# A linear-attention state kept in 32 columns instead of 128, and table work moved ahead of the key features on VectorE

## The chip, the cores and the metric

The kernel runs on one core of one Trainium2 chip. Its time is the device time of one execution in microseconds (us). Inside the core, five engines work side by side, each through its own list of instructions in order: TensorE (PE in the profile, its weight loader PEld), VectorE (DVE), ScalarE (ACT), GpSimd (POOL) and SyncE (SP, which here only starts DMAs). They meet through semaphores alone: an instruction may wait until a semaphore has reached a count, and may raise one when it is done. TensorE's products land in PSUM, in eight banks of 512 float32 columns for each of 128 partitions.

## The reference, cut to what matters

The input x is 16 batches of 512 tokens with 128 features. Around two sub-blocks stands an AdaLN frame, with shift, scale and gate of each computed from a condition vector:

```python
h = _layernorm(x) * (1 + ca) + sa
x = x + ga * attention(h)
h = _layernorm(x) * (1 + cb) + sb
x = x + gb * ffn(h)
```

In the attention, a gate sends each token to 2 of 8 experts. The copies of the tokens are sorted by batch and expert, at most 256 for each pair of the two, and every pair is a sequence of its own. Expert weights give k and v, a shared weight gives q, and q and k then go through a feature map (two small products, multiplied). There are 8 heads with 16 features each. Linear attention without a softmax runs over each sequence:

```python
def step(Sst, qkv):                       # a chunk of the sequence, every head for itself
    attn  = einsum('bihd,bjhd->bhij', qb, kb) * causal
    intra = einsum('bhij,bjhe->bihe', attn, vb)
    inter = einsum('bihd,bhde->bihe', qb, Sst)          # Sst: 16 x 16 per head
    Sst   = Sst + einsum('bjhd,bjhe->bhde', kb, vb)
    return (Sst, intra + inter)
```

The results go back to their tokens, are weighted by the gate, normalized per head and multiplied with an output weight. The ffn is a linear layer, a SwiGLU, a mixture of 8 experts with 4 per token beside a shared expert, a linear layer and a second SwiGLU.

## The kernel before, in words

There are three parts. Up to about 118 us the tokens are normalized and routed, and their rows are scattered into DRAM in the order of batch and expert (`routed_rows`). Up to about 700 us the attention runs over these rows. Then the experts of the second sub-block run to the end. The change lies in the second part, except for one small instruction in the first.

**Blocks and slots.** The sorted rows are cut into 152 blocks of 128 rows, in three groups of 4, 6 and 6 batches (40, 56 and 56 blocks); every expert's rows begin a block of their own within a group. A loop `for n in ITERATIONS` runs from -6 to 151, and each engine's function has such a loop, with the order of one turn written out by hand. One turn is called a slot. Several blocks are under way at once: in slot n TensorE attends for block n, makes the scores of block n+1, the state product of n+2 and the keys and values of n+5. Even and odd slots differ in that work on pairs of blocks is done in one of them.

**A slot on TensorE**, in order:
- `scores(n+1)`, L1451: 8 products k times q in tiles of 32 rows by 128 columns, for the two heads (even and odd) of each of four strips of 32 partitions. They go to the four PSUM banks `wide`.
- `attend(n)`, L1511: 8 products of v with the masked scores in tiles of 128 rows by 32 columns, into bank 2.
- `states(n+2)`, L1495: one product, masked k features times v, 128 rows of output (all features of all heads of k) by 128 columns (those of v), into bank 1.
- `keys_values(n+5)`, L1426: one product of 384 columns, k twice and v, with the weight of the block's expert.
- in even slots `turn` (L1413, four transposes of loaded rows); in odd ones `turn_outputs` (L1440, two transposes of `oTs`) and `turn_k` (L1433, two).
- in some slots products for tables and for the second sub-block's input.
- `carried(n+1)`, L1503: the summed state (stationary) times the masked q, one 128x128 product, which begins the sums in bank 2 that `attend(n+1)` adds to in the next slot.

The profile counts each product of float32 twice, so 8 products are 16 instructions and one is 2.

**A slot on VectorE** (L1585 to L1598), in order: `mask_scores(n+1)` (L1553, causal mask and sequence ends, all scores of a block in one instruction of 1024 columns), `mask_q(n+2)` (L1578), `k_features(n+5)` (L1546, the two halves of the feature map multiplied), `mask_states(n+2)` (L1563, the state product times `headm`, which is 1 in the 16x16 squares where k and v are of the same head and 0 elsewhere), `sum_state(n+2)` (L1571, old state times `carry` plus this product), then `late_tables` (L438), `post_freed` and `post_dve`. `carry` is 0 or 1 per block: a sequence either goes on or begins anew. `late_tables` makes in small parts, one per slot, what groups 2 and 3 need later: which experts the tokens chose, counts, row numbers for the scatters, and per block the expert, the sequence ends and the masks; later also the gate's weights. `post_*` is the work that brings attended rows back to their tokens and prepares the second sub-block; it begins at slot 78.

**ScalarE** copies from PSUM: `oTs` (L1351, after `attend` of an odd slot), the masked k (L1344), the first k half and v (L1323, L1326, which wait for L1426 and are waited for by L1546), the turned rows (L1316), k split into even and odd heads (`kx`, L1334), and output rows (L1358). **GpSimd** waits in every slot for the masked scores (`s_a`) and then issues indirect DMAs: scatters of later groups' rows (L261) and gathers of attended rows (L921). SyncE loads the sorted rows two blocks at a time and stores the attended ones.

**What sets the order around the change.** Only the written order on each engine and the semaphores. The state goes around this ring: `states(m)` waits for the masked k of block m, for v, and (`s_sh`) for `mask_states(m-1)`, since the PSUM area is one; `mask_states(m)` waits for the product (`s_st`); `sum_state(m)` waits for it and for `attend(m-4)`, whose state buffer it takes; `carried(m+1)` waits for the sum (`s_sm`), for the masked q and for every second copy `oTs`. `sm`, `qm`, `km` and `kf` have four buffers each inside `hq`, `sh` has two. `scores(n)` waits for `mask_scores(n-1)`, since `wide` is one buffer.

Of the kernel before, what the change touches and what calls it, by code (L numbers as in the profile page):

```python
# [5 lines left out]
ALU = mybir.AluOpType  # L6
# [8 lines left out]
P = 128  # L15
D = 128
# [9 lines left out]
DK = 16  # L26
# [26 lines left out]
def adaln_block(nc, x, gate_wT, q_w, k_w, v_wT, fmT, norm_c, o_wT, lin0, lin0_b, s1w1, s1b1, s1w2, s1b2, fgateT,  # L53
                ew1, ew3, ew2, shw1, shw3, shw2, lin1, lin1_b, s2w1, s2b1, s2w2, s2b2, cT, wmod, out):
    ctx = ExitStack()
    with ctx:
# [24 lines left out]
        headm = sb("headm", [P, P])  # L81
        parity = sb("parity", [P, 2])
        reach = sb("reach", [P, 2, P])
        column = sb("column", [P, P])
# [629 lines left out]
        def routing_vector(dve):  # L714
# [68 lines left out]
            for i in range(NB + 1):  # L783
# [27 lines left out]
                elif i == COUNT + 2:  # L811
                    bound_gates()
                    dve.sem_inc(s_bound, 1)
                    for par in range(2):
                        link(dve.tensor_reduce(parity[:, par:par + 1],
                                               headm[:, :].rearrange("p (h r) -> p h r", r=2 * DK)[:, :, par * DK],
                                               AX.X, ALU.add))
                elif i == COUNT + 3:
                    segments(dve, 0, 0)
# [393 lines left out]
        att = tb("att", [P, 2, 4, 2 * P])  # L1213
        sh = tb("sh", [P, 2, P])
        kf, km, qm, sm = (hq[:, 4 * i:4 * i + 4, 0:D] for i in range(4))
        assert NT * B0[1] >= 16
# [183 lines left out]
        def attention_tensor(pe):  # L1400
# [88 lines left out]
            def states(m):  # L1489
                if m:  # L1490
                    pe.wait_ge(s_sh, m)
                pe.wait_ge(s_kf, min(m + 3, NBK))
                pe.wait_ge(s_km, m + 1)
                pe.wait_ge(s_ve, m + 1)
                pe.matmul(bank[1][:, 3 * P:4 * P], km[:, m % 4, :], vx[:, m % 6, :, 0:DK], start=True,  # L1495
                          stop=True).then_inc(s_st, 1)

            def carried(n):
                if n >= 2:
                    pe.wait_ge(s_oc, n // 2)  # L1500
                pe.wait_ge(s_sm, n)
                pe.wait_ge(s_qm, n + 1)
                pe.matmul(bank[2][:, n % 2 * P:(n % 2 + 1) * P], sm[:, (n + 3) % 4, :], qm[:, n % 4, :],  # L1503
                          start=(n % 2 == 0), stop=True, skip_group_check=True)

# [34 lines left out]
        def attention_vector(dve):  # L1540
# [18 lines left out]
            def mask_states(m):  # L1559
                dve.wait_ge(s_st, m + 1)  # L1560
                if m >= 2:
                    dve.wait_ge(s_sm, m - 1)
                dve.tensor_tensor(sh[:, m % 2, :], bank[1][:, 3 * P:4 * P], headm[:, :],  # L1563
                                  ALU.mult).then_inc(s_sh, 1)

# [19 lines left out]
            for n in ITERATIONS:  # L1585
# [3 lines left out]
                if is_block(n + 2):  # L1589
                    mask_q(n + 2)  # L1590
                if is_block(n + 5):
                    k_features(n + 5)
                if is_block(n + 2):
                    mask_states(n + 2)
                    sum_state(n + 2)
                late_tables(dve, n)
                post_freed(dve, n)
# [267 lines left out]
```

## Time and profile before

| | |
|---|---|
| time, median of 3 runs | 1166.22 us (1163.61 to 1167.88) |
| the profiled execution | 1162.11 us, of which the span of its instructions 1160.4 us |
| TensorE's granted clock, mean over the span | 0.971 |
| busy share: TensorE, its weight loader | 89%, 65% |
| VectorE, ScalarE, GpSimd | 78%, 55%, 44% |
| the chain that ended last | TensorE 56%, VectorE 23%, ScalarE 9%, "issue" 6% |

Busy shares are averages over three unlike parts. A matmul's busy time is modelled: products overlap in the pipeline, so the sum of single durations on TensorE is more than the time that passes. The chain goes back from the last instruction, at each step to what released it or to the instruction before it on its engine; "issue" is time for which the profile shows no releaser. In the rows below, `x` is a number of instructions, a form is written as output, `<-`, input, each as partitions x elements, and what stands in square brackets or after a bar is the engine's idle time before the instruction and what ended it. `hq` is the store in which `kf`, `km`, `qm` and `sm` lie, so several operations have it for a name.

### The profile page before, as it was taken

How to read it: one execution, taken by the hardware profiler on the slowest of the kernel's cores; microseconds unless marked ns; L12 is line 12 of the kernel's file. 1: busy time of each engine (PE TensorE's matmuls, PEld its weight loads, DVE VectorE, ACT ScalarE, POOL GpSimd, SP SyncE). 2: the span in 40 equal slices, each digit the busy share in tenths (PEclk: the TensorE clock that was granted, in tenths of full speed). 3: DMA queues.
4: the chain of work that ended last, by engine and by line, in shares of the span. 5: the costliest groups of instructions: out<-in, count | busy, mean ns of one | idle time of the engine just before them, and what ended most of it. 6: DMA issues, size and time to landing. Idle time of an engine off the chain costs nothing.

```text
span 1160.4 us, 26189 instructions
## 1 busy us (share of the span) xinstructions
PE 1031.6 (89%) x8982; PEld 757.3 (65%) x8982; DVE 902.8 (78%) x2107; ACT 640.8 (55%) x1575; POOL 512.3 (44%) x477
## 2 busy tenths in 40 slices
PE   6778788799998889999998988979998899899997
PEld 4555555566675566667665766747775677677774
DVE  7876667799985568877788777898888887877765
ACT  2444334455554456666565655746666666465564
POOL 2173244403334542322212227858886554366552
PEclk9988899999998899999999999999999999899999
DMA  9997233323333332222222124331633043115230
GB/s 299 334 398 121 69 111 113 110 75 100 110 105 92 93 98 75 71 73 67 72 70 66 55 83 124 93 103 35 172 103 95 17 136 101 54 46 150 82 92 19
DMA packets 87057, 124.17 MB, mean 107 GB/s; under 512 B 11280, under 2 KB 70160, under 8 KB 82832
## 3 DMA queue, kind: packets, MB, share of 16 engines
q1 hardware_dynamic: 76688, 97.30, 28.6%
q0 software_dynamic: 10240, 25.18, 7.8%
q8 instruction: 77, 1.26, 0.5%
q14 instruction: 52, 0.43, 0.1%
HBM read 71.32 MB, written 51.13 MB: 106 GB/s over the span
## 4 chain that ended last, share of the span: by engine, by line
PE 56%; DVE 23%; ACT 9%; issue 6%; another core or an unknown queue 4%; DMA 0%; DVEq 0%; POOL 0%; SPq 0%; ACTq 0%; POOLq 0%
PE wide L1451 8%; PE bank L1426 7%; PE bank L1511 6%; PE bank L1713 5%; PE wide L1703 5%; PE bank L1703 5%; DVE epp L1789 4%; PE bank L1495 4%; DVE kvw L1796 3%; PE bank L1503 2%; PE bank L1440 2%; PE bank L1413 2%; DVE att L1553 2%; ACT epp L1764 1%
## 5 line engine op out<-in xcount | busy, mean ns | idle before, releaser
L1666 POOL TENSOR_TENSOR kvw<-kvw,hq 128x512 f32<-128x512 f32 x128 | 171.3, 1338 | 149.2 <-ACT kvw L1756 148.9
L261 POOL DMA_INDIRECT routed_rows<-hq,idxs x128 | 129.5, 1012 | 238.6 <-DVE att L1553 108.2
L921 POOL DMA_INDIRECT gst<-attended_rows,idxs x128 | 136.9, 1069 | 207.7 <-DVE att L1553 106.6
L1553 DVE SCALAR_TENSOR_TENSOR att<-reach,endrel,wide 128x1024 f32<-128x1024 f32 x152 | 194.5, 1280 | 39.1 <-PE wide L1451 21.3
L1789 DVE TENSOR_TENSOR epp<-kvw,epp 128x512 fp32r<-128x512 f32 x160 | 144.3, 902 | 77.8 <-ACT epp L1764 75.5
L1713 PE MATMUL bank<-epp,w2p 128*128 128x512 f32 x480 | 161.2, 445 | 12.5 <-DVE epp L1789 12.5
L1764 ACT ACTIVATE epp<-kvw 128x512 fp32r<-128x512 f32 x160 | 100.8, 630 | 96.3 <-DVE kvw L1796 95.8
L1703 PE MATMUL bank<-hp,w1p 128*128 128x512 f32 x480 | 138.4, 397 | 0.0
L1703 PE MATMUL wide<-hp,w3p 128*128 128x512 f32 x480 | 137.4, 395 | 0.0
L1426 PE MATMUL bank<-kvw,turned 128*128 x304 | 131.0, 513 | 3.9 <-ACT turned L1316 1.6
L1451 PE MATMUL wide<-turned,kx 32*128 32x128 f32 x2432 | 113.6, 299 | 18.9 <-DVE att L1553 13.0
L1756 ACT ACTIVATE kvw<-bank 128x512 f32<-128x512 f32 x160 | 94.7, 592 | 58.1 <-PE wide L1703 57.2
L1713 PEld LDWEIGHTS bank<-epp,w2p 128*128 128x128 f32 x480 | 87.5, 191 | 52.5 <-issue 20.8
L1451 PEld LDWEIGHTS wide<-turned,kx 32*128 32x128 f32 x2432 | 84.8, 188 | 39.6 <-issue 22.9
L1796 DVE TENSOR_TENSOR kvw<-wide,kvw 128x512 f32<-128x512 f32 x160 | 109.0, 681 | 0.4 <-POOL kvw L1666 0.4
L1511 PE MATMUL bank<-att,vx 128*32 128x128 f32 x2432 | 103.9, 281 | 5.1 <-issue 4.6
L1703 PEld LDWEIGHTS bank<-hp,w1p 128*128 128x128 f32 x480 | 90.9, 190 | 21.7 <-issue 0.7
L1703 PEld LDWEIGHTS wide<-hp,w3p 128*128 128x128 f32 x480 | 91.0, 190 | 20.2
L1323 ACT ACTIVATE k1s<-bank 128x128 f32<-128x128 f32 x152 | 41.7, 275 | 111.1 <-PE bank L1426 94.0
L1351 ACT ACTIVATE oTs<-bank 128x256 f32<-128x256 f32 x76 | 29.2, 385 | 127.1 <-PE bank L1511 83.7
L1546 DVE TENSOR_TENSOR hq<-bank,k1s 128x128 f32<-128x128 f32 x152 | 43.8, 288 | 66.7 <-ACT vx L1326 41.3
L1495 PE MATMUL bank<-vx,hq 128*128 128x128 f32 x304 | 76.1, 332 | 1.3 <-DVE hq L1546 0.5
(264 smaller groups left out, 1851.5 us busy)
## 6 DMA issues: line engine op xcount, KB each, us to landing
hq<-weight_rows SPq DMA_DIRECT2D x16, 2048.0 KB
rows<-routed_rows SPq DMA_DIRECT2D x76, 256.0 KB
routed_rows<-zero SPq DMA_DIRECT2D x2, 7168.0 KB
attended_rows<-ob SPq DMA_DIRECT2D x76, 128.0 KB
routed_rows<-zero SPq DMA_DIRECT2D x1, 5120.0 KB, 20.1
out<-fin SPq DMA_DIRECT2D x16, 256.0 KB, 2.4
routed_rows<-hq,idxs POOLq DMA_INDIRECT x128
gst<-attended_rows,idxs POOLq DMA_INDIRECT x128
```

The source lines that it names most:

```text
L261: pool.indirect_dma_start(hs[s], bass.IndirectOffsetOnAxis(idxs[:, t, k:k + 1], 0), hq[:, t, :], None, bounds_check=BLOCKS[s] * P - 1, oob ...
L921: pool.indirect_dma_start(gst[:, u, k, :], None, orow[s], bass.IndirectOffsetOnAxis(idxs[:, t, k % TOPA:k % TOPA + 1], 0), bounds_check=BL ...
L1426: pe.matmul(bank[1][:, 0:KV], turned[:, n // 2 % 3, 0, n % 2, :], kvw[:, bass.ds(w, KV)], start=True, stop=True).then_inc(s_kv, 1)
L1451: mm = pe.matmul(wide[:, p, par * P:(par + 1) * P], kx[r, n // 2 % 2, par, a * P:(a + 1) * P], turned[r, n // 2 % 3, 1, a, :], start=True, ...
L1495: pe.matmul(bank[1][:, 3 * P:4 * P], km[:, m % 4, :], vx[:, m % 6, :, 0:DK], start=True, stop=True).then_inc(s_st, 1)
L1511: mm = pe.matmul(bank[2][32 * p:32 * p + 32, n % 2 * P:(n % 2 + 1) * P], v[:, (4 * p + par) * DK:(4 * p + par + 2) * DK], att[:, n % 2, p, ...
L1553: dve.scalar_tensor_tensor(out=att[:, n % 2, :, :], in0=reach[:, :, :].rearrange("p a c -> p (a c)").unsqueeze(1) .to_broadcast([P, 4, 2 * ...
L1666: pool.tensor_tensor(g, g, rows_of(1 - b % 2, n, n + 1), ALU.mult).then_inc(s_eu, 1)
L1703: mm = pe.matmul(ps[:, :], w[:, wk, n, :], hp[:, b % 2, hk, :], start=(wk + hk == 0), stop=(hk == 1))
L1713: mm = pe.matmul(bank[0][:, :], w2p[:, wk, n, :], epp[:, k % RING, hk, :], start=(n + wk + hk == 0), stop=(n == NU - 1 and hk == 1))
L1789: dve.tensor_tensor(epp[:, (k - 1) % RING, 1, :], ep[:, (k - 1) % RING, :], epp[:, (k - 1) % RING, 0, :], ALU.subtract).then_inc(s_el, 1)
L1796: dve.tensor_tensor(ep[:, k % RING, :], up_bank[k % RING][:, :], eg[:, k % RING, :], ALU.mult).then_inc(s_ep, 1)
```

## The change

The state of a block becomes narrow. A strip of 32 partitions holds two heads of k; of the 128 columns of v it needs only the 32 of the same two heads. So `states` becomes four products, one per strip, each with 32 columns of the strip's k as the stationary side and the 32 columns of v of its two heads as the moving one, into the strip's 32 partitions and the same 32 columns of bank 1. `sh` and `sm` hold 32 columns instead of 128. The mask for them is `pairm`, made once in the routing part from `parity` (1 for the partitions of even or of odd heads). `carried` becomes four products as well: for each strip the 32x32 square of the state times the strip's masked q, into the strip's partitions of bank 2. The semaphore of `states` is raised by the last of its four; all waits keep their counts.

On VectorE the call of `late_tables` moves from behind `sum_state` to between `mask_q` and `k_features`. No other engine's order changes.

```diff
@@ -80,6 +80,7 @@
         ident = sb("ident", [P, P])
         headm = sb("headm", [P, P])
         parity = sb("parity", [P, 2])
+        pairm = sb("pairm", [P, 2, DK])
         reach = sb("reach", [P, 2, P])
         column = sb("column", [P, P])
         eslot = sb("eslot", [P, E])
@@ -815,6 +816,7 @@
                         link(dve.tensor_reduce(parity[:, par:par + 1],
                                                headm[:, :].rearrange("p (h r) -> p h r", r=2 * DK)[:, :, par * DK],
                                                AX.X, ALU.add))
+                    link(dve.tensor_copy(pairm[:, :, :], parity[:, :].unsqueeze(2).to_broadcast([P, 2, DK])))
                 elif i == COUNT + 3:
                     segments(dve, 0, 0)
                     segments(dve, 0, 1)
@@ -1211,8 +1213,9 @@
         turned = tb("turned", [P, 3, 2, 2, P])
         kx = tb("kx", [P, 2, 2, 2 * P])
         att = tb("att", [P, 2, 4, 2 * P])
-        sh = tb("sh", [P, 2, P])
-        kf, km, qm, sm = (hq[:, 4 * i:4 * i + 4, 0:D] for i in range(4))
+        sh = tb("sh", [P, 2, 2 * DK])
+        kf, km, qm = (hq[:, 4 * i:4 * i + 4, 0:D] for i in range(3))
+        sm = hq[:, 12:16, 0:2 * DK]
         assert NT * B0[1] >= 16
         oTs = tb("oTs", [P, 2 * P])
         ob = tb("ob", [P, 2, 2, D])
@@ -1492,16 +1495,21 @@
                 pe.wait_ge(s_kf, min(m + 3, NBK))
                 pe.wait_ge(s_km, m + 1)
                 pe.wait_ge(s_ve, m + 1)
-                pe.matmul(bank[1][:, 3 * P:4 * P], km[:, m % 4, :], vx[:, m % 6, :, 0:DK], start=True,
-                          stop=True).then_inc(s_st, 1)
+                for p in range(4):
+                    mm = pe.matmul(bank[1][32 * p:32 * p + 32, 3 * P:3 * P + 2 * DK],
+                                   km[:, m % 4, 32 * p:32 * p + 32], vx[:, m % 6, 2 * p:2 * p + 2, 0:DK],
+                                   start=True, stop=True)
+                mm.then_inc(s_st, 1)
 
             def carried(n):
                 if n >= 2:
                     pe.wait_ge(s_oc, n // 2)
                 pe.wait_ge(s_sm, n)
                 pe.wait_ge(s_qm, n + 1)
-                pe.matmul(bank[2][:, n % 2 * P:(n % 2 + 1) * P], sm[:, (n + 3) % 4, :], qm[:, n % 4, :],
-                          start=(n % 2 == 0), stop=True, skip_group_check=True)
+                for p in range(4):
+                    r = slice(32 * p, 32 * p + 32)
+                    pe.matmul(bank[2][r, n % 2 * P:(n % 2 + 1) * P], sm[r, (n + 3) % 4, :], qm[r, n % 4, :],
+                              start=(n % 2 == 0), stop=True, skip_group_check=True)
 
             def attend(n):
                 pe.wait_ge(s_a, n + 1)
@@ -1560,8 +1568,8 @@
                 dve.wait_ge(s_st, m + 1)
                 if m >= 2:
                     dve.wait_ge(s_sm, m - 1)
-                dve.tensor_tensor(sh[:, m % 2, :], bank[1][:, 3 * P:4 * P], headm[:, :],
-                                  ALU.mult).then_inc(s_sh, 1)
+                dve.tensor_tensor(sh[:, m % 2, :], bank[1][:, 3 * P:3 * P + 2 * DK],
+                                  pairm[:, :, :].rearrange("p a d -> p (a d)"), ALU.mult).then_inc(s_sh, 1)
 
             def sum_state(n):
                 dve.wait_ge(s_sh, n + 1)
@@ -1588,12 +1596,12 @@
                     mask_scores(n + 1)
                 if is_block(n + 2):
                     mask_q(n + 2)
+                late_tables(dve, n)
                 if is_block(n + 5):
                     k_features(n + 5)
                 if is_block(n + 2):
                     mask_states(n + 2)
                     sum_state(n + 2)
-                late_tables(dve, n)
                 post_freed(dve, n)
                 post_dve(dve, n)
         ph.close()
```

## Rows read from the trace of the kernel before

**Rows 1.** The page's busy line: busy us, share of the span, instructions.

```profile
PE 1031.6 (89%) x8982; PEld 757.3 (65%) x8982; DVE 902.8 (78%) x2107; ACT 640.8 (55%) x1575; POOL 512.3 (44%) x477
```

**Rows 2.** Windows: us, busy us (instructions) by engine, PEclk, DMA share, GB/s.

```profile
264.00:316.00 52.00, 50.66 (x677) 35.62 (x677) 49.66 (x104) 27.56 (x88) 15.55 (x16) 1.00 0.35 103
```

**Rows 3.** Chain of waits, one packed slot: start us, us, what.

```profile
320.57 0.66 PE wide L1451 x16
321.23 0.57 PE bank L1511 x16
321.80 0.42 PE bank L1495 x2
322.22 0.65 PE bank L1426 x2
322.87 0.44 PE bank L1413 x4
323.30 0.22 PE bank L1503 x2
```

**Rows 4.** Lines by form, PEld: busy us, mean ns, idle before.

```profile
L1511 PEld LDWEIGHTS bank<-att,vx 128*32 128x32 f32 x2432 | 59.2, 109 | 27.0 <-issue 8.6 <-DVE att L1553 0.6
...
L1495 PEld LDWEIGHTS bank<-vx,hq 128*128 128x128 f32 x304 | 46.3, 192 | 33.6 <-issue 30.6 <-DVE sh L1563 2.1 <-DVE hq L1546 0.9
```

**Rows 5.** Lines by form, VectorE, 118 to 700 us.

```profile
L1571 DVE SCALAR_TENSOR_TENSOR hq<-hq,carry,sh 128x128 f32<-128x128 f32 x152 | 56.0, 368 | 5.4
...
L1563 DVE TENSOR_TENSOR sh<-bank,headm 128x128 f32<-128x128 f32 x152 | 42.6, 281 | 1.4 <-remote 1.4
...
L384 DVE TENSOR_TENSOR work<-wfull,choice 128x672 f32<-128x672 f32 x8 | 6.8, 848 | 0.0
...
L1070 DVE COPY logit<-bank 128x32 f32<-128x32 f32 x6 | 1.1, 184 | 0.0
...
L1094 DVE SCALAR_TENSOR_TENSOR tmp<-tmp,var 128x32 f32<-128x32 f32 x3 | 0.6, 193 | 0.1
```

**Rows 6.** Timeline of VectorE: start us, us, instruction, [idle before].

```profile
273.90 1.28 DVE L1553 SCALAR_TENSOR_TENSOR att<-reach,endrel,wide 128x1024 f32<-128x1024 f32 x1
275.10 0.35 DVE L1578 SCALAR_TENSOR_TENSOR hq<-column,erel,turned 128x128 f32<-128x128 f32 x1
...
277.09 1.28 DVE L1553 SCALAR_TENSOR_TENSOR att<-reach,endrel,wide 128x1024 f32<-128x1024 f32 x1
```

**Rows 7.** Timeline of the weight loader, the load of L1495.

```profile
276.68 0.30 PEld L1495 LDWEIGHTS bank<-vx,hq 128*128 128x128 f32 x2 [0.20 <-issue]
```

**Rows 8.** Waits, 118 to 700 us: total us, times, longest us.

```profile
PEld bank L1440 <- ACT oTs L1351: 51.8, 50, 2.6
...
DVE hq L1546 <- ACT vx L1326: 41.3, 49, 3.1
...
PE wide L1451 <- DVE att L1553: 13.0, 22, 2.5
```

**Rows 9.** Timeline of GpSimd, three indirect DMAs.

```profile
269.36 0.97 POOL L261 DMA_INDIRECT routed_rows<-hq,idxs  x1 [2.21 <-DVE att L1553]
272.78 0.97 POOL L261 DMA_INDIRECT routed_rows<-hq,idxs  x1 [2.45 <-DVE att L1553]
...
279.14 0.97 POOL L261 DMA_INDIRECT routed_rows<-hq,idxs  x1 [2.21 <-DVE att L1553]
```

**Rows 10.** Timeline of ScalarE, two copies oTs.

```profile
274.21 0.38 ACT L1351 ACTIVATE oTs<-bank 128x256 f32<-128x256 f32 x1 [1.91 <-PE bank L1511]
...
280.57 0.38 ACT L1351 ACTIVATE oTs<-bank 128x256 f32<-128x256 f32 x1 [1.68 <-PE bank L1511]
```

**Rows 11.** Chain of waits, 268 to 273 us.

```profile
268.93 1.53 PE wide L1451 x16
...
270.72 1.29 DVE att L1553
```

## The prediction, made before the change was run

> **What bounds the kernel now.** I read the page's busy line first, then the stretches of the middle part, then the chain of waits inside it, then who waits for whom. The busy line has TensorE at 89% and VectorE at 78% of the span [rows 1]; a share says little here, because the kernel has three parts and the change touches nearly only the second, the 152 attention blocks that run from about 131 to 700 us, some 3.7 us each. In one stretch of it, where VectorE makes table parts, TensorE is busy for 50.66 and VectorE for 49.66 of 52.00 us [rows 2]: both are full, so the chain has to say which one is late. The reader is to see in a packed slot of the chain that it runs through TensorE alone, line after line: 0.66 + 0.57 + 0.42 + 0.65 + 0.44 + 0.22 = 2.96 us [rows 3]. No slot of this kind can be shorter unless one of these six numbers falls.
>
> The same rows price something that the change touches. L1503 and L1495 are both one 128x128 product with 128 columns (two instructions each), yet one takes 0.22 us and the other 0.42 [rows 3]: the second follows L1511, which uses another tile shape. The 16 instructions of L1451 and of L1511 go four side by side, so four steps of 0.11 us would be 0.44; they take 0.66 and 0.57. A change of tile shape so costs 0.20 us into 128*128, 0.22 into 32*128 and 0.13 into 128*32. The weight loader shows it too: it sat idle for 0.20 us before L1495, released by nothing [rows 7].
>
> In other slots something else holds TensorE. It waited for VectorE's masked scores 22 times, 13.0 us in all; before L1440 it waited for ScalarE's copy oTs 50 times, 51.8 us [rows 8]. That copy starts when attend (L1511) is reported done, and this report hangs on GpSimd: its indirect DMAs started at 272.78 and 279.14 us and the copies at 274.21 and 280.57, both 1.43 us later [rows 9, 10], though the products themselves were packed. GpSimd starts each DMA after VectorE's masked scores.
>
> **The change part by part.** All sums are against the profiled execution, 1162.11 us (span 1160.4); the median of the three runs shown is 1166.22, 4.1 us above it, and I carry this over at the end.
>
> *State product (L1495).* One product becomes four of shape 128*32 with 32 moving columns, right behind L1511 of the same shape. The shape change in front goes (-0.20 us) and one appears in front of L1426 (+0.20). Two steps of 0.11 us remain as steps of narrower products: from a quarter (0.06 for both, as 32 columns are a quarter of 128) to as now, if the weight loads set the step. A load of 32 columns has 109 ns against 192 for 128 [rows 4], so neither end is excluded: -0.16 to 0.
>
> *Carried product (L1503).* One product becomes four of shape 32*32, which no row shows. The steps stay 2 x 0.11, as the moving side keeps 128 columns. Going into the shape is new: I take 0.13, the price into the other shape with 32-column loads; the bounds are 0 and the 0.22 of L1451. Leaving it into L1451 I leave at 0.22, since each of the three places where the shape changes in a packed slot pays; the other bound is no change at all, -0.22 (a rival below).
>
> The page "TensorEngine Tiling (Array Packing)" of the Trainium skill says under "Key Properties" that going from one tiling mode to another drains the engine, while another tile of the same mode does not; by it 32*32 next to 32*128 is such a change, and the sum would be the one I make.
>
> Together a slot whose limit is TensorE changes by -0.03 to +0.13 us. I take +0.02, near the lower end, because the four narrow loads can lie side by side as those of L1511 do. 102 slots do not wait at L1440: 102 x 0.02 = +2.0 us (-3 to +13). In the 50 that do, what TensorE saves ahead of L1440 only lengthens that wait, and the 0.13 at L1503 lies behind it: 50 x 0.13 = +6.5 us.
>
> *VectorE's two state operations.* L1563 takes 281 ns on average and L1571 368; operations with 32 elements take 184 (from PSUM) and 193 (the same two-step kind) [rows 5]. So each slot loses 0.10 + 0.17 = 0.27 us of VectorE's time, 41 us over 152 blocks. Nearly all lies beside TensorE. Only where TensorE waits for VectorE does it count: 13.0 us in 22 waits, 0.59 on average. VectorE falls behind over one to three slots before such a wait, so 0.27 to 0.8 us of lead is regained. I take 9 of the 13 us (3 if table work eats the lead, 13 if all goes): -9.0 us.
>
> *Table parts moved.* No instruction is added or dropped and no DMA is among them; their waits are for counts, end products and exponents made one or more slots before. Queued behind them on VectorE are now L1546, L1563 and L1571 of the same slot, and behind those TensorE's state and key products and ScalarE's mask_k. In a full slot a part takes 848 ns [rows 5], and VectorE's period is 3.19 us (273.90 to 277.09), with the masked scores through at 275.18 and the masked q beginning at 275.10 [rows 6]. With the part in between, the masked states would be through about 0.25 + 0.85 + 0.25 + 0.10 = 1.45 us after 275.18, so at 276.63; the product that needs them began at 276.68 [rows 7] and would begin some 0.11 earlier. The cover is used up to within 0.1 us: without it, each of some 24 such slots (three kinds of eight instructions, of which one row stands) would pay up to 0.1 us. Where VectorE stands idle before L1546 for ScalarE's vx (49 times, 41.3 us [rows 8]), the part now fills the gap, and TensorE gets the next masked scores sooner. That gain is already within the 9.0 us: it cannot exceed what TensorE waits for VectorE. What is late next is the pair GpSimd to oTs, which no edit touches.
>
> *The mask pairm.* One operation of about 0.2 us in the routing part (184 ns for 32 elements [rows 5]), 0 to 0.2 on the path; I count 0.
>
> Sum: +2.0 + 6.5 - 9.0 = -0.5 us, so 1161.6 for the profiled kind and 1165.7 beside the median; I say 1165. With each term at its ends, 1158 to 1173 is the forecast's own range.
>
> **Rivals.** *No shape change between L1503 and L1451.* Both would use 32-row tiles. Then 0.22 us more go in each slot that TensorE sets, about 90 of 152: -20 us, 1145. For it: the row strips are the same. Against it: L1451, L1511 and L1495 each pay, and rows show no pair of shapes that does not.
>
> *Slower: the report of the scores falls behind GpSimd's DMA.* At 268.93 us L1451 stood for 1.53 us in the chain, where a packed slot has 0.66, and VectorE began the next masked scores only at 270.72 [rows 11]; GpSimd's DMA had started at 269.36 [rows 9], 0.50 us behind the beginning of the scores. Where the scores began more than that ahead of the DMA they were reported 0.7 us sooner. The longer L1503 pushes the scores later by 0.13, and a faster VectorE starts the DMA earlier. If this decides in 18 more slots, at 0.75 us each, it costs 13.5 us: 1179. It decides from the point where scores begin less than half a microsecond before GpSimd starts. Against it: in the packed stretches without GpSimd it cannot happen.
>
> *Slower by far: the four row tiles of L1503 go one after the other*, because all write one PSUM bank (L1451's four write four banks). Eight steps of 0.11 instead of two are +0.66 us in some 150 slots, +99 us: 1264. For it: no row has several row tiles in one bank. Against it: L1511 writes one bank from four column tiles, to four separate groups of partitions, at 0.11 a step, and the new tiles too have separate partitions. "TensorEngine Tiling (Array Packing)" says under "Gotcha 1: PSUM Pressure" that different row tiles can't use one PSUM bank at the same time, which is this rival.
>
> *The move does nothing*, as VectorE is full in the table slots whatever the order, and only 3 us of the 13 come back: +5.5 us, 1171.
>
> **How the numbers follow.** 0.5% is 5.8 us; a smaller difference can hardly be told from none. Forecast 0.45 (faster 0.08, same 0.32, slower 0.05); no shape change 0.24, faster; GpSimd 0.20, slower; one bank 0.04, slower; the move without effect 0.07 (same 0.06, slower 0.01). So faster 0.32, same 0.38, slower 0.30. Of the two larger cases on either side the range takes in most: 1146 to 1181, leaving out half of the first rival and all of the one-bank case, about 0.16.
>
> **What would show it.** In a packed slot the chain should have no 0.42 at the state product, about 0.75 to 0.85 at L1426 and 0.35 at the carried product; 0.44 at L1451 instead of 0.66 would be the first rival, 0.9 at the carried product the one-bank case. The two VectorE operations should stand at some 184 and 200 ns; if either stays above 250, the 9.0 us are too many. TensorE's waits for masked scores should fall from 13.0 towards 4 us, and those for oTs rise above 51.8; more pieces of L1451 over 1.2 us would be GpSimd's case. The forecast is wrong if the time leaves 1158 to 1173, and its reasons are wrong if the wait for oTs falls.

## The result: 17 us slower

The changed kernel took 1181.4 us (median of 10 runs, 1172.87 to 1189.04), the kernel before 1164.92 us (median of 10, 1155.69 to 1170.12). The ratio is 1.0146, with a 95% interval of 1.0104 to 1.0188: 12 to 22 us slower, where 1165 was forecast and 1146 to 1181 given as the range. Runs of either kernel differ by some 15 us, so single profiles are read below for where time goes, and ratios for how much.

The profiled execution took 1175.47 us (span 1173.7), 13.4 us more than the one before. From the first masked scores to the last (starts of the 152 instructions of `mask_scores`) 577.1 us pass instead of 564.7, so nearly all lies in the attention part. A slot is counted below from the start of one block's masked scores to that of the next: slots 0 to 24 take 103.2 instead of 94.6 us, 24 to 50 take 84.1 instead of 85.4, 50 to 78 take 110.4 instead of 107.0, the later ones 279.4 instead of 277.7.

In the changed kernel `carried` is L1511, `states` L1499, `scores` L1454, `attend` L1519, `keys_values` L1429, `turn_outputs` L1443, `turn` L1416, `mask_scores` L1561. Its busy line, against [rows 1]:

```profile
PE 1039.4 (89%) x10806; PEld 743.2 (63%) x10806; DVE 874.3 (74%) x2108; ACT 642.5 (55%) x1575; POOL 511.8 (44%) x477
```

VectorE does 28 us less, TensorE has 1824 more instructions at the same share. The chain of waits of the changed kernel in one even slot, against [rows 3] (columns: start us, us, what):

```profile
326.53 0.66 PE wide L1454 x16
327.19 0.57 PE bank L1519 x16
327.76 0.10 PE bank L1499 x7
327.86 0.03 issue
327.88 0.91 PE bank L1429 x2
328.79 0.44 PE bank L1416 x4
329.23 0.35 PE bank L1511 x8
...
330.81 0.06 PE bank L1499 x8
330.87 0.84 PE bank L1429 x2
```

The 0.42 of the state product has become 0.06 to 0.13, the 0.65 behind it 0.84 to 0.91, the carried product 0.35 instead of 0.22, the scores still 0.66. The slot takes 3.06 us instead of 2.96, and with the last two lines, those of the next slot, it would be 2.92. VectorE's two operations, against [rows 5] (lines by form, 118 to 715 us):

```profile
L1579 DVE SCALAR_TENSOR_TENSOR hq<-hq,carry,sh 128x32 f32<-128x32 f32 x152 | 38.7, 254 | 5.8 <-DVE sh L1571 0.5
L1571 DVE TENSOR_TENSOR sh<-bank,pairm 128x32 f32<-128x32 f32 x152 | 27.4, 181 | 2.1 <-remote 2.0
```

Now who waits for whom (118 to 720 us; us in total, times, longest; `remote` is a release that the profile can't place), first in the kernel before, beside [rows 8], then in the changed one:

```profile
DVE att L1553 <- PE wide L1451: 21.3, 38, 2.6
...
PEld bank L1440 <- issue: 10.3, 27, 2.7
DVE att L1553 <- remote: 8.7, 4, 2.4
```

```profile
DVE att L1561 <- PE wide L1454: 44.2, 59, 2.3
...
PEld bank L1443 <- ACT oTs L1354: 36.6, 51, 3.6
...
DVE att L1561 <- remote: 27.5, 14, 4.7
PEld bank L1443 <- issue: 25.5, 27, 3.0
...
PE bank L1429 <- issue: 10.4, 35, 0.5
...
PE wide L1454 <- DVE att L1561: 8.9, 14, 2.1
```

TensorE's waits for masked scores fell from 13.0 to 8.9 us. VectorE's waits for the scores rose from 21.3 + 8.7 to 44.2 + 27.5. The load for L1443 waited 36.6 + 25.5 = 62.1 us, as before (51.8 + 10.3 = 62.1). A new wait of 10.4 us stands before the keys' product, in 35 blocks, with no releaser.

The chain of 131 to 712 us by line says the same in shares of these 581 us; the kernel before, then the changed one:

```profile
by line: PE wide L1451 15.3%; PE bank L1426 12.9%; PE bank L1511 12.5%; another core or an unknown queue 7.8%; PE bank L1495 7.5%; issue 7.4%; PE bank L1503 4.1%; PE bank L1440 3.8%; DVE att L1553 3.4%; PE bank L1413 3.2%; PE bank L1433 2.3
```

```profile
by line: PE bank L1429 18.8%; PE wide L1454 15.5%; PE bank L1519 13.8%; issue 9.0%; PE bank L1511 7.4%; another core or an unknown queue 6.6%; PE bank L1416 4.4%; PE bank L1443 3.6%; PE bank L1436 2.5%; PE bank L1499 2.2%; DVE att L1561 1.8
```

State and keys' products together hold 7.5 + 12.9 = 20.4% before and 2.2 + 18.8 = 21.0% after: what leaves the chain at the one stands at the other. The carried product holds 4.1% before and 7.4% after, 24 and 43 us. Masked scores fall from 3.4 to 1.8%, 9 us. A share of the chain is no price yet; that is for the experiments.

### The profile page after: what moved, and what is told of

Read it like the earlier page. It is cut to its first block, busy times and chain, and to the rows that moved or that the text cites. A ratio compares the mean times of both kernels' runs of the same rounds, so it can differ in the third digit from the quotient of the medians.

```text
span 1173.7 us, 29883 instructions
## 1 busy us (share of the span) xinstructions
PE 1039.4 (89%) x10806; PEld 743.2 (63%) x10806; DVE 874.3 (74%) x2108; ACT 642.5 (55%) x1575; POOL 511.8 (44%) x477
## 4 chain that ended last, share of the span: by engine, by line
PE 60%; DVE 21%; ACT 7%; issue 7%; another core or an unknown queue 4%; DMA 0%; DVEq 0%; POOL 0%; SPq 0%; ACTq 0%; POOLq 0%
PE bank L1429 10%; PE wide L1454 8%; PE bank L1519 7%; PE bank L1721 5%; PE wide L1711 5%; PE bank L1711 5%; DVE epp L1797 4%; PE bank L1511 4%; DVE kvw L1804 3%; PE bank L1416 2%; PE bank L1443 2%; ACT epp L1772 1%; PE bank L1436 1%; PE bank L1499 1%
## 5 line engine op out<-in xcount | busy, mean ns | idle before, releaser
L1561 DVE SCALAR_TENSOR_TENSOR att<-reach,endrel,wide 128x1024 f32<-128x1024 f32 x152 | 194.4, 1279 | 73.2 <-PE wide L1454 44.2
L1429 PE MATMUL bank<-kvw,turned 128*128 x304 | 143.3, 554 | 13.8 <-issue 10.4
L1454 PE MATMUL wide<-turned,kx 32*128 32x128 f32 x2432 | 115.5, 301 | 10.2 <-DVE att L1561 8.9
L1721 PEld LDWEIGHTS bank<-epp,w2p 128*128 128x128 f32 x480 | 88.4, 193 | 46.7 <-issue 21.9
L1454 PEld LDWEIGHTS wide<-turned,kx 32*128 32x128 f32 x2432 | 86.0, 189 | 43.3 <-issue 40.6
L1519 PE MATMUL bank<-att,vx 128*32 128x128 f32 x2432 | 105.0, 285 | 4.1 <-issue 3.7
L1711 PEld LDWEIGHTS wide<-hp,w3p 128*128 128x128 f32 x480 | 91.4, 190 | 20.4
L1519 PEld LDWEIGHTS bank<-att,vx 128*32 128x32 f32 x2432 | 60.1, 110 | 25.4 <-issue 6.9
```

The costliest lines, as they stand in the source:

```text
L1429: pe.matmul(bank[1][:, 0:KV], turned[:, n // 2 % 3, 0, n % 2, :], kvw[:, bass.ds(w, KV)], start=True, stop=True).then_inc(s_kv, 1)
L1454: mm = pe.matmul(wide[:, p, par * P:(par + 1) * P], kx[r, n // 2 % 2, par, a * P:(a + 1) * P], turned[r, n // 2 % 3, 1, a, :], start=True, ...
L1519: mm = pe.matmul(bank[2][32 * p:32 * p + 32, n % 2 * P:(n % 2 + 1) * P], v[:, (4 * p + par) * DK:(4 * p + par + 2) * DK], att[:, n % 2, p, ...
L1561: dve.scalar_tensor_tensor(out=att[:, n % 2, :, :], in0=reach[:, :, :].rearrange("p a c -> p (a c)").unsqueeze(1) .to_broadcast([P, 4, 2 * ...
L1711: mm = pe.matmul(ps[:, :], w[:, wk, n, :], hp[:, b % 2, hk, :], start=(wk + hk == 0), stop=(hk == 1))
L1721: mm = pe.matmul(bank[0][:, :], w2p[:, wk, n, :], epp[:, k % RING, hk, :], start=(n + wk + hk == 0), stop=(n == NU - 1 and hk == 1))
```

## The experiments

Each ratio is against the kernel before on the same chip, with its 95% interval; 0.001 is 1.2 us.

### Which part loses: six kernels

The table move alone (in the kernel before), and all but the move (in the changed kernel):

```diff
                 if is_block(n + 2):
                     mask_q(n + 2)
+                late_tables(dve, n)
                 ...
                     sum_state(n + 2)
-                late_tables(dve, n)
```

> The kernel before with late_tables moved to between mask_q and k_features, state of 128 columns as before. Theory G (GpSimd's indirect DMAs hold back TensorE's reports, and any edit that shifts VectorE against GpSimd changes how many are held): between -4 and +8 us, since the move changes only some table slots. Theory M (the moved tables delay the key features and the state): +10 to +17 us, the whole loss. Theory N (the narrow products themselves cost TensorE time, more instructions and shape changes): 0 within 4 us.

> The kernel after with late_tables back at the end of VectorE's slot; state of 32 columns. Theory G: +5 to +15 us, most of it in slots 0 to 24 and 50 to 98, where GpSimd issues two indirect DMAs in a slot or gathers beside scatters. Theory M: 0 within 4 us. Theory N: +10 to +17 us, spread over all 152 slots at about 0.1 us each.

Measured: 1.0002 (0.9966 to 1.0037) for the move, 1.0128 (1.0072 to 1.0184) without it. No effect of the move is seen; the narrow state is the loss.

Both products narrow with VectorE as wide as before, and VectorE narrow with the products as before:

```diff
+                dve.tensor_tensor(sh[:, m % 2, :].rearrange("p (a d) -> p a d", a=4),
+                                  bank[1][:, 3 * P:3 * P + 32].unsqueeze(1).to_broadcast([P, 4, 32]), ...
```

```diff
-                dve.tensor_tensor(sh[:, m % 2, :], bank[1][:, 3 * P:4 * P], headm[:, :],
+                dve.tensor_tensor(sh[:, m % 2, 0:32], bank[1][:, 3 * P:3 * P + 32], headm[:, 0:32],
```

> The kernel before with both products of the state made by four narrow ones, but with VectorE's two operations still 128 columns wide (the mask operation reads the 32 columns four times) and the tables at the end of the slot. Theory GP (TensorE's new order of reports, with the state product reported sooner and the scores starting later, meets GpSimd's indirect DMAs worse): +9 to +17 us, the whole loss. Theory GV (the faster VectorE releases GpSimd's DMA sooner, and that catches the reports): within 5 us of the kernel before.

> The kernel before with VectorE's two state operations on the first 32 columns only, and TensorE's products as before; three quarters of the state's columns are left at zero. Theory GP: 0 to -9 us, as VectorE only becomes faster. Theory GV: +9 to +17 us, the whole loss.

Measured: 1.0123 (1.0080 to 1.0165) for the products, 0.9981 (0.9953 to 1.0009) for VectorE: -2.2 us (-5.5 to +1.0). In that last kernel TensorE waited for masked scores 8.7 us instead of 13.0, but VectorE waited for the scores 31.6 + 12.8 instead of 21.3 + 8.7.

One product at a time:

```diff
+                for p in range(4):      # states alone; carried stays one product on 128 columns
+                    mm = pe.matmul(bank[1][32 * p:32 * p + 32, 3 * P:3 * P + 2 * DK], ...
```

```diff
+                for p in range(4):      # carried alone, on the diagonal squares of a state of 128 columns
+                    r = slice(32 * p, 32 * p + 32)
+                    pe.matmul(bank[2][r, ...], sm[r, (n + 3) % 4, r], qm[r, n % 4, :], ...
```

> The kernel before with the state product alone made by four narrow ones (VectorE 128 columns wide, one carried product). Theory F: 6 more instructions than the kernel before against 12 with both, so about half of the loss, +5 to +9 us. Theory O: the whole loss, +12 to +17 us, or none, if the carried product made it.

> The kernel before with the carried product alone made by four narrow ones (VectorE and state product as before). Theory C: +0.13 us in every slot, as it lies behind every wait, +10 to +19 us. Theory R: half of that or less, +3 to +9 us, as waits absorb a part.

Measured: 1.0022 (0.9987 to 1.0058) for the state product, 1.0120 (1.0084 to 1.0156) for the carried one. So the loss is the carried product's, +14.0 us (+9.8 to +18.2), and the state product, which was to pay for it, gives no gain (+2.6 us, -1.5 to +6.8). Singly the parts make 0.2 + 2.6 + 14.0 - 2.2 = 14.6 us of the 17. The chain of the kernel with the carried product alone, 131 to 712 us, has that product (there L1505) at 7.1% instead of 4.1%:

```profile
by line: PE wide L1451 15.4%; PE bank L1426 14.9%; PE bank L1513 13.8%; PE bank L1495 8.6%; issue 7.9%; PE bank L1505 7.1%; another core or an unknown queue 5.1%; PE bank L1413 4.3%; PE bank L1440 3.4%; PE bank L1433 2.3%; DVE att L1555 2.3
```

### Without GpSimd's indirect DMAs: three kernels

In the kernel before, the changed one, and the one with the state product alone narrow:

```diff
-            pool.indirect_dma_start(hs[s], bass.IndirectOffsetOnAxis(idxs[:, t, k:k + 1], 0), hq[:, t, :], None, ...
+            pool.dma_start(hs[s][row:row + P, :], hq[:, t, :]).then_inc(s_scat[s], 16)
...
-                    pool.indirect_dma_start(gst[:, u, k, :], None, orow[s], ...
+                    pool.dma_start(gst[:, u, k, :], orow[s][row:row + P, :]).then_inc(s_g[u], 16)
```

> The kernel before, with GpSimd's indirect DMAs of the attention part (96 scatters, 128 gathers) replaced by plain DMAs from GpSimd to and from fixed rows, so the rows that the attention reads are in another order. Theory G: TensorE's late reports vanish (scores reported over 0.3 us late: 84 of 152 before, under 15 here) and the attention part falls from 565 us by 30 us or more. Theories M and N say nothing of it: a change of a few us.

> The kernel after with the same replacement of indirect by plain DMAs. Theory G: no slower than the kernel before with the replacement, by -10 to +3 us. Theories M and N: slower than it by the whole 12 to 17 us, as GpSimd has no part in the loss.

> The kernel before with the state product alone narrow, and plain DMAs in place of the indirect ones (1098 us with the wide product). If the held reports eat the saving: 150 blocks x 0.17 us less, 11 us of bare register load more, so 1080 to 1090. If the saving is not real (the time only moves into the keys' product): 1095 to 1101.

Measured: 0.9430 (0.9396 to 0.9463), 0.9407 (0.9370 to 0.9444) and 0.9352 (0.9326 to 0.9377); in medians 1098, 1094 and 1093 us; the third lies between its two forecasts. GpSimd and VectorE's waits in the first of them, 118 to 720 us (lines; then waits):

```profile
L926 POOL DMA_DIRECT2D gst<-attended_rows x96 | 51.9, 542 | 199.2 <-DVE att L1556 118.2 <-PE bank L997 65.2 <-DMA attended_rows<-ob 8.7
L263 POOL DMA_DIRECT2D routed_rows<-hq x96 | 51.8, 542 | 191.9 <-DVE att L1556 160.9 <-DVEq L361 30.0 <-issue 1.1
```

```profile
DVE att L1556 <- PE wide L1454: 11.3, 24, 2.3
```

The plain DMAs move the same bytes from the same engine and queue, at 0.54 us each instead of 0.97 [rows 9], and nothing is held: of 152 scores none is reported over 0.3 us later than usual (semaphore events of the trace), where 84 were before. The indirect ones so cost the kernel before 66 us (5.7%) and the changed one 86 (1.0146 - 0.9407). Without them the state product saves 0.0078 (9 us, within 4 to 14), and all the rest of the change (the carried product, VectorE's narrow operations and the moved tables, not taken apart here) costs 0.0055 (6 us, 1 to 12). The change as a whole is then level with the kernel before it: 0.0023 less, give or take 0.0050.

### More instructions alone: two kernels

```diff
+                for p in range(4):      # overwritten by the wide product behind them
+                    pe.matmul(bank[1][32 * p:32 * p + 32, 3 * P:3 * P + 32], km[:, m % 4, 32 * p:32 * p + 32], ...
                 pe.matmul(bank[1][:, 3 * P:4 * P], km[:, m % 4, :], vx[:, m % 6, :, 0:DK], start=True,
```

> The kernel before with four narrow products (128x32 weights, 32 columns) issued in each block right behind attend and ahead of its wide state product, which overwrites them: 16 more instructions of TensorE, nothing else. Theory F (GpSimd's indirect DMA stops TensorE's supply of instructions for some 0.7 us, and more instructions per slot run into that more often): the time of its own in the next kernel, plus 8 to 20 us. Theory O (the order and shape of the reports around the state product is what costs): no more than the next kernel's own step, within 5 us.

> The same four extra products in the kernel with plain DMAs in place of the indirect ones (1098 us without them). Both theories: 0.06 to 0.15 us for 152 blocks, so 1107 to 1121 us; this is the products' own price on TensorE.

Measured: 1.0100 (1.0055 to 1.0146) with the indirect DMAs, and 0.9544 (0.9500 to 0.9588) without, which is 0.0114 over the kernel without the extra products. Eight more loads and eight more products per block cost 12 to 13 us either way, so nothing shows that the indirect DMAs punish their number; theory F fell.

### The bare register load: two kernels

Every fourth block TensorE's queue loads the numbers of four experts ahead of the keys' product. Behind the short state product this stood bare; in the chain of the changed kernel it is 0.06 us of states, then 0.38 with no releaser, then the keys' product.

```profile
324.34 0.06 PE bank L1499 x8
324.41 0.38 issue
324.79 0.91 PE bank L1429 x2
```

```diff
-                if n % 4 == 0:
-                    pe.load(place, expert[0:1, n:n + 4])
...
+                if n % 4 == 3 and n + 1 < NBK:      # behind the keys' product of this block
+                    pe.load(place, expert[0:1, n + 1:n + 5])
```

> The kernel after, with the register load of four experts' numbers moved from ahead of the first of four keys' products to behind the fourth one of the group before. Theory R (this load lies bare behind the short state product): the step from state to keys product falls back to 0.17 us in every fourth block, 37 x 0.3 = 11 us, so 1166 to 1174. Theory C (the carried product alone makes the loss): 1178 to 1185, no change.

> The kernel before with the same moved load. Theories R and C: within 4 us of the kernel before, as the load is covered by the wide state product (0.36 against 0.33 us, 37 x 0.04 = 1.3 us).

Measured: 1.0116 (1.0082 to 1.0149) in the changed kernel, 3.5 us under it but not clear of it; 1.0008 (0.9976 to 1.0040) in the kernel before. The waits of the changed kernel with the moved load suggest why so little came of it (the keys' product is L1428, `turn_outputs` L1446):

```profile
PEld bank L1446 <- ACT oTs L1354: 44.9, 65, 3.5
PEld bank L1446 <- issue: 27.5, 13, 3.1
...
PE bank L1428 <- issue: 1.1, 2, 0.6
```

The wait before the keys' product fell by 9.3 us (10.4 to 1.1), and the wait before `turn_outputs` rose by 10.3 (62.1 to 72.4). What is saved ahead of that wait goes into it, as far as one profile of each kernel tells.

### GpSimd's start: five kernels

If the indirect DMA hurts by where it falls, its start can be moved: GpSimd's slot then waits for the attended block, or for the keys, instead of the masked scores.

```diff
                 if n > 0:
-                    pool.wait_ge(s_a, n)
+                    pool.wait_ge(s_o, n)        # or: pool.wait_ge(s_kv, min(n + 5, NBK))
```

> The kernel before with the same start of GpSimd's slot. If the place counts: 1115 to 1155 us, and within 8 us of the kernel after with the same start. If not: within 8 us of the kernel before.

> The kernel after, with GpSimd's slot started by the attended block n-1 (s_o) instead of the masked scores (s_a). If what counts is where the DMA falls against TensorE's reports, the DMA then starts behind the report of attend and the scores are reported ahead of the next one: scores reported over 0.3 us late fall from 69 to under 30, and the time falls to 1110 to 1150 us, under the kernel before. If an indirect DMA costs its time wherever it falls: within 8 us of the kernel after.

> The kernel before with GpSimd's slot started by the reported keys and values (s_kv, block n+4) instead of the masked scores. The stretch in which reports are held would then fall behind the turn, and a second DMA of the slot on attend instead of the scores: 1115 to 1135 us, at or under the 1132 of the start by s_o. If a stopped supply of instructions counts more than a held report, 1135 to 1150, as it then falls on the scores' sixteen instructions.

> The kernel before with the state product alone narrow, the register load moved, and GpSimd's slot started by the attended block (1132 us with this start alone). If the saving of the state product is real once the load is covered and the reports are free: 0.10 to 0.17 us a block less, 1108 to 1122 us. If GpSimd's DMA then stops the supply of its instructions in most slots: 1128 to 1138.

> The kernel after with the register load moved and GpSimd's slot started by the attended block (0.978 of the kernel before with that start alone; the kernel before with that start is at 0.973). If the bare load is 8 to 11 us of it: 0.968 to 0.971, level with the state product alone (0.969). If the load is covered anyway by GpSimd's stops: 0.975 to 0.980.

Measured: the kernel before with the start by `s_o` 0.9731 (0.9690 to 0.9772), by `s_kv` 0.9840 (0.9791 to 0.9888); the changed one by `s_o` 0.9779 (0.9738 to 0.9821), with the moved load as well 0.9744 (0.9720 to 0.9767); the state product alone with both 0.9687 (0.9652 to 0.9722). In the kernel before, waiting for `s_o` is so worth 31 us (27 to 36). With it the change is 5.6 us slower than the kernel before it (give or take 7), with the load moved 1.5, so no gain is shown and the loss no longer stands clear of the noise. The fastest kernel of the study, 36 us under the kernel before, has the narrow state product, one carried product, the moved load and the later start; against the later start alone (0.9731) its lead is not clear of the noise.

The changed kernel with the later start shows in its timeline what such a DMA does to TensorE (start us, us, instruction, idle before):

```profile
197.50 0.73 PE L1454 MATMUL wide<-turned,kx 32*128 32x128 f32 x16
...
197.86 0.97 POOL L262 DMA_INDIRECT routed_rows<-hq,idxs  x1 [0.30 <-issue]
...
198.62 0.25 PE L1499 MATMUL bank<-vx,hq 128*32 128x32 f32 x3
199.34 0.18 PEld L1499 LDWEIGHTS bank<-vx,hq 128*32 128x32 f32 x5 [0.59 <-issue]
199.36 0.28 PE L1499 MATMUL bank<-vx,hq 128*32 128x32 f32 x5 [0.49 <-issue]
199.47 1.28 DVE L1561 SCALAR_TENSOR_TENSOR att<-reach,endrel,wide 128x1024 f32<-128x1024 f32 x1 [0.80 <-PE wide L1454]
```

Three of the eight instructions of one state product ran, then neither load nor product began for 0.7 us, with no wait between them; they go on 1.5 us behind the DMA's start. The scores, through at 198.23, became known to VectorE only at 199.47. Both TensorE's reports and its own instructions stand still; in 23 of this kernel's state products such a gap ends 1.38 to 1.54 us behind a DMA's start.

## Why the prediction was wrong

**The reading of the packed slot held.** No 0.42 at the state product, 0.75 to 0.85 at the keys' (0.84 to 0.91 measured), 0.35 at the carried one, 0.66 at the scores: the sum, +0.02 us a slot, was measured at -0.04 to +0.10. "No shape change" fell with the 0.66. So did the one-bank case: the four tiles of L1511 share a PSUM bank and take 0.35 us, not 0.9. By "Gotcha 1: PSUM Pressure" of "TensorEngine Tiling (Array Packing)" in the Trainium skill different row tiles can't use one PSUM bank at the same time; the 0.35 decides against that here, where the tiles also write separate partitions. By "Key Properties" of the same page of the Trainium skill a change of tiling mode drains the engine; the trace agrees, with 0.35 at L1511 where the same two steps took 0.22.

**The step that failed: "102 slots do not wait at L1440: 102 x 0.02".** The 0.02 is 0.13 of the carried product less 0.11 of the state product, so it let what the one saves pay for what the other costs: -11.2 us in these slots against +19.8 over all 152. In the runs the state product's saving was worth nothing (+2.6 us, -1.5 to +6.8) and the carried product cost +14.0. The count was off as well: `turn_outputs` stands in odd slots only, so the 50 waits are 50 of 76, and most even slots lead into one too. The mechanism that I had put down for 50 slots, that a saving ahead of L1440 only lengthens a wait, agrees with the moved load (9.3 against 10.3). I counted a slot as free when its wait at L1440 was not in the list; but a held report can end late in the scores too, and there the list names VectorE's waits, not TensorE's. That the indirect DMAs make the saving worthless is shown: without them it is 9 us. The sign that I had named for this mechanism did not come: waits put down to oTs fell from 51.8 to 36.6 us, and with those that have no releaser they are 62.1 us as before.

The range was added up wrongly too. With each term at its ends the sum runs from -3 + 6.5 - 13 = -9.5 to +13 + 6.5 - 3 + 0.2 = +16.7 us, which beside the median is 1157 to 1183, not 1158 to 1173. The upper end has the state product saving nothing and VectorE giving back 3 us, which is near what the runs gave one by one; taking the middle of those terms was the error.

The chain of the changed kernel shows how one such stretch runs:

```profile
223.19 3.41 another core or an unknown queue
226.60 0.02 issue
226.62 0.39 ACT oTs L1354
227.01 0.04 issue
227.06 0.44 PE bank L1443 x2
227.49 0.22 PE bank L1436 x2
227.71 0.35 PE bank L1511 x8
228.06 0.66 PE wide L1454 x16
```

A report that the profile cannot place holds the copy oTs for 3.41 us; behind it come the transposes, the carried product and the scores, one after the other. The state and keys' products are not among them: they ran while it was held.

**The rival that came nearest had 0.20, and its number was partly luck.** It said that a longer carried product pushes the scores behind GpSimd's DMA in 18 more slots and costs 13.5 us, 1179 in all; 1181.4 was measured, 14.0 us of the loss by that product alone. The changed kernel's timeline has the picture that I had read from [rows 9, 11]:

```profile
365.89 0.73 PE L1454 MATMUL wide<-turned,kx 32*128 32x128 f32 x16
...
366.55 1.04 POOL L262 DMA_INDIRECT routed_rows<-hq,idxs  x1 [0.30 <-issue]
...
367.00 0.51 PE L1499 MATMUL bank<-vx,hq 128*32 128x32 f32 x7
...
368.00 0.20 PE L1499 MATMUL bank<-vx,hq 128*32 128x32 f32 x1 [0.48 <-issue]
368.08 1.28 DVE L1561 SCALAR_TENSOR_TENSOR att<-reach,endrel,wide 128x1024 f32<-128x1024 f32 x1 [1.72 <-PE wide L1454]
```

The scores ran from 365.89 to 366.62, the masked scores began at 368.08, 1.53 us behind the DMA's start. But the semaphore events do not show more of this. Scores reported over 0.3 us late fell from 84 of 152 to 69 in the changed kernel and 71 with the carried product alone; only those over 1.5 us late rose, from 7 to 14 in either. Nor did the sign come that I had named: pieces of the scores over 1.2 us in the chain (131 to 712 us) fell from 8 to 4. The limit was misread too: in the kernel before, 34 of 36 scores that began 0.6 to 0.7 us ahead of a DMA were late, and none of eight at 0.7 to 0.8 (each with no other DMA in the microsecond before), so it lies near 0.7 us and not at half a microsecond.

What did grow is the number of slots over 4.5 us: 31 in the kernel before, 30 with the tables moved, 32 with VectorE narrow and 31 with the state product narrow, but 35 with the carried product alone narrow, 36 with both products and 37 in the changed kernel; without the indirect DMAs it is 8 in each of the three. These slots sum to 174.6 us before and 209.3 after, so six more of them cost 15 us beyond six ordinary ones of 3.2 us. In slots 0 to 24 there are 7 before and 12 after. Against the rival I held that it cannot happen in packed stretches without GpSimd; in slots 24 to 50, with some 20 DMAs, the change indeed loses nothing (84.1 instead of 85.4 us), but that was no argument, since it needs only the other stretches. What I lacked was the total: nothing in my sum said what the held reports cost the kernel before, 66 us.

**The clock was in no term.** The longer slots go with TensorE's clock. Two windows of the changed kernel (columns as in [rows 2], PEclk the third from the end):

```profile
139.00:142.40 3.40, 1.31 (x24) 0.95 (x28) 0.82 (x3) 0.89 (x4) 1.94 (x2) 1.00 0.32 116
142.50:145.90 3.40, 3.40 (x41) 2.35 (x34) 2.72 (x7) 1.74 (x7) 0.54 (x1) 0.50 0.15 43
```

TensorE had worked for 1.31 of 3.40 us; in the stretch behind that it was granted the lower of its two levels, 1.2 instead of 2.4 GHz, and the keys' product at 143.97 took 1.58 us in the chain where 0.84 is usual. Slots 0 to 24, before and after:

```profile
132.50:227.10 94.60, 78.57 (x1057) 55.92 (x1058) 71.15 (x163) 40.15 (x129) 42.65 (x43) 0.99 0.36 111
130.90:234.10 103.20, 86.36 (x1352) 57.59 (x1348) 65.98 (x164) 40.85 (x130) 43.11 (x44) 0.93 0.32 104
```

Summed over the 151 slots, by whether any of the slot ran at the lower level (one profile of each kernel):

| kernel | lower level, us | slots without it, mean us | slots with it, mean us |
|---|---|---|---|
| before | 21.9 | 143, 3.64 | 8, 5.51 |
| changed | 39.8 | 135, 3.59 | 16, 5.80 |
| carried product alone | 34.5 | 136, 3.72 | 15, 5.30 |
| state product alone | 48.5 | 135, 3.63 | 16, 5.02 |

At the full clock the changed kernel's slots are no longer than before, and of its slots over 4.5 us 13 touch the lower level instead of 5, the other 24 instead of 26. So the whole loss of its profile stands in slots that run in part at the lower clock; with the carried product alone about half does. The state product alone has a lower granted clock over many runs as well: a mean of 0.960 in 12 runs, beside 0.968 in 17 of the kernel before on that chip. Without the indirect DMAs the lower level takes 0.2 to 3.4 us in the three kernels. Whether the clock makes these slots long, or the same stops make both, was not tested.

**VectorE's term was mis-sized.** I took 9.0 of 13 us back. The narrow operations save 0.10 + 0.11 us (181 and 254 ns; I had 200 for the second, and named 250 as the sign that 9.0 is too many), and the runs give 2.2 us (-1.0 to +5.5). TensorE's waits for VectorE fell by about 4 us; VectorE's waits for held scores grew by 14.4, so an earlier VectorE seems mostly to meet the same report earlier. **The moved tables** show no cost and no gain (+0.2 us, -4.0 to +4.3); the gain was counted inside the 9.0. **The bare register load** was in no term: each fourth block some 0.3 us, 9.3 us of waits in all, which the wide state product had covered. Taking it away gave 3.5 us, not clear of the noise.

What stays open: the experiments place the loss in the carried product, and show that the change loses nothing without the indirect DMAs. What joins the two is read from single profiles and not tested. The carried product alone was not run without those DMAs; what the change adds to the state product costs 14 us with them (1.0146 - 1.0022) and 6 without, and these intervals (8 to 21, 1 to 12) overlap. A delay of the scores alone was not run, nor a kernel that keeps TensorE at the full clock through the held stretches. Which part of the chip holds TensorE's reports while GpSimd issues such a DMA can't be told from these runs.

## What to carry to other kernels

Before pricing edits on a full engine, find out whether the chain's unplaced stretches are one mechanism, and take it away in an experiment: here the neighbour's DMAs cost four times what the edits were about. Where a wait stands in the slot, sort every edit by the side of the wait that it is on; a saving ahead of it and a price behind it need not cancel. Compare the granted clock of both kernels, stretch by stretch, before giving a loss to an instruction. And when a product becomes short, look at what its queue does behind it, as a register load may be left bare.

## What was not expected of the hardware

An indirect DMA of GpSimd (0.97 us of its time) holds back TensorE's reports and at times its next instructions; a plain DMA from the same engine with the same bytes (0.54 us) does not. In the kernel before, 67 of 85 late reports of attend come 1.39 to 1.65 us behind a DMA's start; of the 84 late reports of scores 41 come 0.5 to 0.6 us behind one and 34 come 1.25 to 1.7. Over 96 scatters and 128 gathers this is 66 us of 1166, and starting them behind the attended block instead of the masked scores gives 31 of them back (27 to 36).

With those DMAs, TensorE ran at the lower level of its clock for 22 us of the attention part, in the changed kernel for 40; without them for 3.4 and 0.2.
